# Scattering the first 128 of 1,088 record columns in the ranks stage instead of the keys stage

## The edit

Four units of places (128 columns) are turned into integers by GpSimd itself, each as soon as VectorE has reduced it, and their 32 columns are scattered right away, from `T.place` and `T.rec`, inside the ranks stage. The copy by VectorE at the end of the stage covers the other 960 columns. In the keys stage a batch has 30 columns instead of 34, and the counts of the semaphores take in what was scattered before.

```diff
+UNIT = 32
+EARLY = 4
@@ ranks_stage, gpsimd
+                for n in range(EARLY):
+                    w = slice(n * UNIT, (n + 1) * UNIT)
+                    pool.wait_ge(S["r_place"], n + 1)
+                    nc.gpsimd.tensor_copy(T.place[:, w], place[:, w]).then_inc(S["ring"], 1)
+                    wait_apart(pool, S["pool_passed"], S["ring"], n + 1)
+                    for c in range(n * UNIT, (n + 1) * UNIT):
+
+                        pool.indirect_dma_start(out=A["recs"][:, :],
+                                                out_offset=bass.IndirectOffsetOnAxis(ap=T.place[:, c:c + 1], axis=0),
+                                                in_=T.rec[:, c, :], in_offset=None).then_inc(S["scat"][0], 16)
@@ ranks_stage, vector
-                nc.vector.tensor_copy(T.place[:, :], place[:, :])
+                nc.vector.tensor_copy(T.place[:, EARLY * UNIT:ROWS], place[:, EARLY * UNIT:ROWS])
@@ keys_stage
-        BATCH = ROWS // (2 * BLOCKS)
+        BATCH = (ROWS - EARLY * UNIT) // (2 * BLOCKS)
+        BEFORE = (16 * EARLY * UNIT, 0)
@@ keys_stage, gpsimd
-                            wait_apart(pool, S["pool_passed"], S["scat"][h], n * (16 * BATCH))
-                            at = (n * 2 + h) * BATCH
+                            wait_apart(pool, S["pool_passed"], S["scat"][h], n * (16 * BATCH) + BEFORE[h])
+                            at = (n * 2 + h) * BATCH + EARLY * UNIT
...
-                            wait_apart(pool, S["pool_passed"], S["ring"], n * 2 + h + 1)
+                            wait_apart(pool, S["pool_passed"], S["ring"], n * 2 + h + 1 + EARLY)
...
-                    pool.wait_ge(S["scat"][u], 16 * BATCH * BLOCKS)
+                    pool.wait_ge(S["scat"][u], 16 * BATCH * BLOCKS + BEFORE[u])
```

More of the change, by code:

```diff
@@ L95, in ranks_stage @@
     pb = lambda name, shape: ctx.enter_context(nc.psum_tensor(name, shape, F32))
-    UNIT = 32
     UNITS = ROWS // UNIT
```

## The computation

```python
xn = layernorm(x)
h = xn @ weight.T
gnn = segment_sum(edge_weight[:, None] * h[dst], src, 8192)      # 139264 edges
q, k, v = split(xn @ w_qkv)                                       # 8 heads of 64
q = softmax(q, axis=-1); k = softmax(elu(k) + 1, axis=-2)
mix = (q @ (k.T @ v)) @ w_proj + b_proj
x = x + gnn + mix
x = x + shared_experts(layernorm(x)) + top2_of_8_experts(layernorm(x))
```

## The kernel as it stood

| | |
|---|---|
| time, median of 3 | 4882.12 us (4878.97 to 4882.78) |
| profiled execution, its time | 4885.76 us |
| profiled execution, its span | 4884.2 us |
| mean granted TensorE clock | 0.901 of full speed |
| TensorE matmul busy | 3960.7 us (81%) |
| GpSimd busy | 2712.4 us (56%) |
| VectorE busy | 2335.6 us (48%) |
| ScalarE busy | 626.4 us (13%) |

### One profiled run, no edit

The page is one execution under the profiler, slowest core; times in us unless marked ns, Lnnn a source line. Parts: engine busy times, 40 slices in busy tenths (PEclk is TensorE's granted clock), DMA queues, the critical chain, the costliest instruction groups (busy, mean ns, idle before and its releaser), DMA issues. The chain is left out here.

```text
span 4884.2 us, 52998 instructions
## 1 busy us (share of the span) xinstructions
PE 3960.7 (81%) x12283; PEld 1929.4 (40%) x12284; DVE 2335.6 (48%) x5086; ACT 626.4 (13%) x1106; POOL 2712.4 (56%) x2904
## 2 busy tenths in 40 slices
PE   4878768778678665898989898989799994888886
PEld 1124334334334332333333333333355552666665
DVE  7873334334334322555555555555444446755554
ACT  5001111111111100000000000000011111144443
POOL 0037777777777722777777777777300003255554
PEclk7569889889889877999999999999899997999999
DMA  0011111011011006777777777777411113266665
GB/s 18 2 65 33 36 44 36 27 44 36 27 44 36 27 32 223 212 218 212 218 211 218 212 218 211 217 212 217 143 61 56 56 61 121 44 112 113 113 113 94
DMA packets 261990, 536.52 MB, mean 110 GB/s; under 512 B 75143, under 2 KB 112775, under 8 KB 259566
## 3 DMA queue, kind: packets, MB, share of 16 engines
q0 software_dynamic: 166912, 409.24, 32.5%
q1 hardware_dynamic: 94958, 126.12, 7.5%
HBM read 430.06 MB, written 105.11 MB: 110 GB/s over the span
## 5 line engine op out<-in xcount | busy, mean ns | idle before, releaser
L859 POOL DMA_INDIRECT rows<-h_dram,idx x1216 | 1164.5, 958 | 436.4 <-issue 295.3
L943 PE MATMUL sums<-rows,onehot 128*128 128x512 f32 x2432 | 1212.2, 619 | 192.4 <-DMA rows<-h_dram,idx 140.5
L536 POOL DMA_INDIRECT recs_dram<-ring_r,ring_i x1088 | 1056.4, 971 | 348.1 <-issue 322.0
L943 PEld LDWEIGHTS sums<-rows,onehot 128*128 128x128 f32 x2432 | 406.5, 189 | 987.7 <-DMA rows<-h_dram,idx 443.8
L894 DVE TENSOR_TENSOR y<-y,sums 128x512 f32 x608 | 417.4, 686 | 682.9 <-PE sums L943 672.2
L876 DVE TENSOR_SCALAR onehot<-iota_f,dw 128x128 f32<-128x128 f32 x1226 | 369.6, 355 | 0.0
L726 PE MATMUL tr<-ident,qn 128*128 128x128 f32 x256 | 47.3, 345 | 326.8 <-DVE qT L643 326.8
L1027 POOL TENSOR_TENSOR rstd<-mv,half 128x4 f32<-128x4 f32 x16 | 16.2, 1010 | 527.9 <-DVE mv L1048 527.9
L1456 POOL DMA_INDIRECT out<-w,idx_r x136 | 216.8, 1594 | 154.6 <-DMA out<-w,idx_r 133.4
L1034 ACT ACTIVATE pr<-logit 128x32 f32<-128x32 f32 x16 | 3.7, 229 | 2066.7 <-DVE logit L1078 2066.7
L1160 PE MATMUL up<-tT,w 128*128 128x512 f32 x512 | 258.7, 670 | 0.0
(11 more groups left out here) (288 smaller groups left out, 5186.9 us busy)
## 6 DMA issues: line engine op xcount, KB each, us to landing
rows<-h_dram,idx POOLq DMA_INDIRECT x1216, 3.7
xin<-in_x SPq DMA_DIRECT2D x17, 1024.0 KB, 7.0
recs_dram<-ring_r,ring_i POOLq DMA_INDIRECT x1088
qT_sb<-qT_dram SPq DMA_DIRECT2D x65, 256.0 KB, 4.2
qT_dram<-qT SPq DMA_DIRECT2D x16, 1024.0 KB, 5.0
h_dram<-h_sb POOLq DMA_DIRECT2D x16, 1024.0 KB, 4.8
y<-in_x SPq DMA_DIRECT2D x8, 2048.0 KB, 21.0
yn_dram<-dst_w SPq DMA_DIRECT2D x64, 256.0 KB, 2.1
```

The lines of the kernel that those rows point to most:

```text
L536: pool.indirect_dma_start(out=A["recs"][:, :], out_offset=bass.IndirectOffsetOnAxis(ap=ring_i[:, h, c:c + 1], axis=0), in_=ring_r[:, h, c, ...
L859: pool.indirect_dma_start(out=rows[:, slot, :], out_offset=None, in_=A["h"][:, :], in_offset=bass.IndirectOffsetOnAxis(ap=idx[:, u, c:c + ...
L943: ins = nc.tensor.matmul(sums[:, bank(s), :], onehot[:, bank(s), h, :], rows[:, slot, :], start=(h == 0), stop=(h == 1))
```

## Forecast, written ahead of the run

The prediction took GpSimd's issuing of scatters to bound the keys stage. From 4882 us it took 162 us off there and added 4 us in the ranks stage: some 4,725 us, 8 times in 10 between 4,712 and 4,744 us.

## On the chip

Run time went down by 3.2%.

The kernel after takes 4727.05 us (median of 4, 4721.92 to 4730.0) against 4880.55 us for the kernel before (median of 4). The ratio is 0.9684, with a 95% interval from 0.9667 to 0.9701: 153.5 us less.

What follows compares the result with a forecast made beforehand.

Steps and rivals of the forecast that it cites:

- That GpSimd, not the wait for `rstd`, sets the block: Keys stage: GpSimd sets the pace, 68 scatters being 86 us of a 90.5 us block; VectorE stands 27 us before rstd.
- 10.1 us per block, times 16: Keys stage: eight fewer scatters of 1.267 us each shorten a block to about 80.4 us, 162 us less over 16 blocks.
- That the loop has room down to 64 us: Keys stage: the rest of the block's loop could run in about 64 us, so GpSimd remains the bound at 80.4 us.
- 4 us more in the ranks stage: Ranks stage: GpSimd needs 168 us for early scatters and copies, ends near 301 us, moving the stage's end about 4 us.
- That the scatters don't disturb the units: Ranks stage: VectorE's 34 units, one per 4.94 us, may lose a little to traffic, with 4 us hidden behind GpSimd.
- The strongest way to the other side: Ranks stage: scatter writes or descriptor writing double each unit's 4.94 us, adding 164 us, about 4,885 us; slower overall: chance 0.03.

## Afterwards

### Why the prediction came out, and where its terms were off

The main cause of the 153.5 us: in the keys stage GpSimd's list of scatters, issue time included, is the longest work of a block, and the change takes eight of its 68 scatters away, at 1.27 us each. The block fell from 90.49 to 80.28 us, and the stage from 1457.3 to 1297.5 us. The same scatters were put where GpSimd had nothing to do, beside VectorE's 34 units of the ranks stage, and there they cost 6.9 us. One run took the two apart: with the early scatters kept and the eight put back into the blocks, the keys stage took 1457.3 us again and the kernel 4883.98 us, beside 4879.18 us for the kernel before in the same comparison.

**That GpSimd, not the wait for `rstd`, sets the block.** The prediction read this from a GpSimd row whose idle time is all "issue" and hand-overs. VectorE's longest wait, 27 us per block before `xn`, was taken as slack and not as the bound. This held. With the power that makes `rstd` moved 16 scatters forward, and all scatters kept, the block stayed at 90.46 us and VectorE's wait at 403.2 us in all. The kernel even lost 18.7 us, because in the first block GpSimd then stood 18.75 us for the variance.

A faster TensorE is no rival cause. Its granted clock in the keys stage was 0.92 in the kernel after and 0.87 in the kernel before, but its busy time in the stage differs by only 4.4 us (1079.1 and 1083.5 us), and behind the first block GpSimd waits in neither kernel for another engine.

**10.1 us per block, times 16.** Per block it was 10.21 us. Over the stage it was 159.8 us where the prediction had 162. The term was mis-sized in the first block: from the start of the stage to the power made in that block went 54.74 us before and 53.18 us after, only 1.6 us less. GpSimd was early there and stood 3.95 us for the variance. In every kernel in which GpSimd was early at that point, the power came 53 to 54 us after the stage's start (53.0 us with the power moved forward, 53.1 us with eight units of 32 columns scattered early instead of four, 53.8 us with eighteen). The other 15 distances gave 153.2 us and the last half block 5.1 us.

**That the loop has room down to 64 us.** It was worked out as 90.5 us less the 27 us of wait. The room was there for this change, which needed 80 us. The size was off: in the kernel that scattered eighteen units early, with 32 scatters left per block, the block stopped at 67.5 us, with GpSimd waiting 18.6 us per block for VectorE. TensorE was busy for 65.5 of these 67.5 us, and VectorE's wait before `qT` for TensorE had grown from 1.0 to 4.3 us per block. The kernel before showed a limit of this kind already: TensorE was busy 1083.5 us in its keys stage, 67.7 us per block, more than the 64 us. Taking VectorE's longest wait off the period left out what TensorE needs. This is read from traces; no run changed TensorE's work.

**4 us more in the ranks stage.** It was 6.9 us. The 128 scatters and four copies took 168.9 us where 168 us were estimated. What the prediction left out stands behind them: 2.05 us from the end of GpSimd's last scatter to the start of the next stage, where the kernel before had 0.26 us from the end of VectorE's copy. The scatters also had one gap of 2.96 us between two of them.

**That the scatters don't disturb the units.** The strongest way to the other side was that small writes or descriptor writing slow VectorE's units or the loads of the aux rows, so that each of 34 units takes 4.94 us more, at the price of 164 us (34 x 4.94 is 168 us). That did not come: the multiply and the reduction took 2.29 us each before and after, and VectorE reached its last copy 0.5 us later. The Trainium skill, "SBUF — State Buffer", section "SBUF: two separate sides", says that GpSimd can't write the descriptors of its DMAs while VectorE runs an operation in a two-port performance mode; no such blocking is seen here, as the scatters beside VectorE's units took a median of 969 ns, and those of the keys stage 958 ns. The traces don't say in which mode these two operations of VectorE run, so this tests the two operations and not the rule.

The sum: 4880.55 - 159.8 + 6.9 = 4727.6 us, and 4727.05 us were measured. From the prediction's own sum, 4882 - 162 + 4 = 4,724 us, 2.2 us less gained and 2.9 us more lost add 5.1 us, and a median of before that is 1.6 us under the 4882.12 us it started from takes 1.6 us off: 4727.5 us.

### What to carry to other kernels

When an engine's row shows no idle time but its own issue and short hand-overs, look there for what sets the time of the stage. Here, moving work from that stage to one where the engine idled saved nearly all of the work's time, up to the length of the idle stretch and no further. The stretch held four units of 32 columns: with eight scattered early the block shrank by the same 10 us again, and yet the kernel took 4739.63 us, no less than the 4727.05 us with four. VectorE's long wait for the busy engine was slack: moving the awaited power forward in GpSimd's queue gained nothing (a block of 90.46 us against 90.49 us), and it cost 18.7 us, as in the first block its input wasn't there yet. How far a block can shrink isn't its length less the longest wait: compare every other engine's busy time per block too (67.7 us of TensorE here, against 63.5 us by the subtraction).

### What the runs showed of the hardware that was not expected

- Gaps of about 3 us came in the early scatters, always behind the same number of them. With four units early there is one, behind the 113th scatter: the next started at 283.38 us in the kernel after and at 283.65 us with the columns scattered twice. With eight units early there are two, behind the 113th and the 226th, and with eighteen units early five, each 113 scatters after the last; they are 2.96 to 3.23 us long. The scatters of the keys stage show none: no idle time before them is above 0.3 us but the hand-overs. The rows show the last scatter ahead of the gap and the first behind it, in the kernel after. The trace calls the gaps "issue", and their cause stays open.

```profile
279.45 0.97 POOL L188 DMA_INDIRECT recs_dram<-rec,place_i  x1 [0.30 <-issue]
...
283.38 0.98 POOL L188 DMA_INDIRECT recs_dram<-rec,place_i  x1 [2.96 <-issue]
```

- GpSimd took 1.9 to 2.8 us from the end of its last scatter into the next stage (2.05, 1.88 and 2.77 us with 4, 18 and 8 units early). The trace has the landing of such a scatter at a median of 2.1 us from its issue. The Trainium skill, "DMA: Bandwidth & Descriptors", section "Anatomy of one DMA — SWDGE (gpsimd) path", gives a fixed cost of about 2.0 us for a DMA issued by GpSimd. The landing of 2.1 us for the 1,536 bytes of a scatter agrees with it. Whether the step into the next stage waits for that landing was not tried.
